# Head of a banded attention stage: one weight load in four slices, and waits placed at the uses

**Profiler page.** One profiled execution on the slowest core, in us unless ns is written; L12 is line 12 of the kernel. 1 busy time (PEld: TensorE's weight loads), 2 busy tenths in 40 slices (PEclk: granted clock), 3 DMA queues, 4 the chain that ended last, 5 costly groups with the idle time before them and its releaser, 6 DMA issues. The chain is left out here.

```text
span 2603.3 us, 36130 instructions
## 1 busy us (share of the span) xinstructions
PE 2198.1 (84%) x12629; PEld 1560.4 (60%) x12664; DVE 1411.4 (54%) x2138; ACT 1210.6 (47%) x2272; POOL 909.4 (35%) x569
## 2 busy tenths in 40 slices
PE   6989989857876788877999999999999999957672
PEld 4555656446765655546777777776777677734241
DVE  4666666545544544543555755566555655543445
ACT  3645455433325644534555555554555455422323
POOL 3524243410003201203555555544555555510101
PEclk9999999988897999998999999999999999978795
DMA  3000000010001000002111211111111111020001
GB/s 108 2 1 1 1 1 1 1 61 1 1 11 37 1 1 1 1 11 106 48 48 48 73 45 40 39 69 48 48 48 48 49 48 48 32 96 1 1 1 65
DMA packets 62367, 84.15 MB, mean 32 GB/s; under 512 B 6132, under 2 KB 41332, under 8 KB 61752
## 3 DMA queue, kind: packets, MB, share of 16 engines
q1 hardware_dynamic: 62264, 82.76, 9.4%
HBM read 74.36 MB, written 4.19 MB: 30 GB/s over the span
## 5 line engine op out<-in xcount | busy, mean ns | idle before, releaser
L1925 DVE RECIPROCAL s_inv_sums<-banks 128x512 f32<-128x512 f32 x64 | 214.7, 3355 | 342.9 <-PE banks L2038 339.5
L1799 POOL TENSOR_TENSOR s_qk_rstd<-s_mean_sq,minus_half 128x8 f32<-128x8 f32 x64 | 118.6, 1853 | 503.5 <-DVE s_mean_sq L1912 503.5
L2031 PE MATMUL banks<-s_probsT,s_v 128*128 128x512 f32 x512 | 230.2, 592 | 0.0
L1862 ACT ACTIVATE s_probsT<-banks,s_minus_bound,s_qk_rstd 128x512 f32<-128x512 f32 x256 | 177.3, 781 | 93.5 <-PE banks L200 89.5
L594 DVE TENSOR_REDUCE s_neg_max<-banks 128x1 f32<-128x512 f32 x256 | 165.3, 684 | 87.8 <-PE banks L660 86.3
L543 ACT ACTIVATE s_probsT<-banks 128x512 f32<-128x512 f32 x256 | 148.6, 600 | 81.7 <-PE banks L674 79.2
L198 PE MATMUL banks<-s_w_proj_hi,xT_hi 128*128 (+1 forms) x512 | 170.8, 334 | 2.9 <-DVE s_ctxT_lo L1973 2.9
L1833 ACT ACTIVATE s_squares<-banks 128x512 f32<-128x512 f32 x64 | 38.2, 597 | 288.9 <-PE banks L200 288.9
L2031 PEld LDWEIGHTS banks<-s_probsT,s_v 128*128 128x128 f32 x512 | 97.1, 190 | 110.0 <-issue 107.4
L1792 POOL TENSOR_TENSOR s_w_proj_lo<-s_w_proj_raw,s_w_proj_hi 128x2048 f32 (+1 forms) x33 | 152.0, 4605 | 13.9 <-ACT s_w_proj_hi L1825 13.9
L1808 POOL TENSOR_TENSOR s_probs_pair_sums<-s_probsT 128x1024 f32<-128x1024 f32 x64 | 150.9, 2359 | 7.2 <-issue 7.2
(11 more groups left out here) (409 smaller groups left out, 5907.9 us busy)
## 6 DMA issues: line engine op xcount, KB each, us to landing
s_w_proj_raw<-l1x_wq SPq DMA_DIRECT2D x33, 512.0 KB, 4.7
s_w_out_raw<-l1x_wo SPq DMA_DIRECT2D x33, 512.0 KB, 3.6
s_w_proj_raw<-l1x_wk SPq DMA_DIRECT2D x33, 256.0 KB, 4.8
s_w_proj_raw<-l1x_wv SPq DMA_DIRECT2D x33, 256.0 KB, 5.2
x_all<-x SPq DMA_DIRECT2D x4, 1024.0 KB, 12.2
s_ctxT<-ctxT SPq DMA_DIRECT2D x8, 512.0 KB, 6.0
x_cur<-x_all SPq DMA_DIRECT2D x4, 1024.0 KB, 7.8
out<-x_all SPq DMA_DIRECT2D x4, 1024.0 KB, 4.3
```

The lines of the kernel that those rows point to most:

```text
L1799: pool.tensor_tensor(rs[:, j, :, :], ms[:, j, :, :], c.mhalf[:, 0:T * HP].rearrange("p (t h) -> p t h", h=HP), ALU.pow) \
L1862: act.activation(probsT[:, h, k, :], pb.ap(("e", h, k)), ACT.Exp, bias=bound[:, 0:1], scale=rs[:, 1, k, h:h + 1]).then_inc(pb.freed(("e", ...
L1925: dve.reciprocal(inv[:, h, :], pb.ap(("sum", h))).then_inc(pb.freed(("sum", h)), 1)
L2031: mm = pe.matmul(pb.ap(("o", h)), v[:, k, h * DX:(h + 1) * DX], probsT[:, h, k, :], start=(k == 0), stop=(k == T - 1))
```

**Timings so far.**

| what | us |
|---|---|
| median of three runs (lowest to highest) | 2605.74 (2604.7 to 2606.8) |
| profiled execution: time, its span | 2605.14, 2603.3 |
| end of the third stage: four normalizations on ScalarE, from 774.09 | 2.92 |
| first instructions of the fourth stage | 777.28 |
| low part of weights, half on VectorE (128x1536), from 787.92 | 1.76 |
| first Pq of tile 0, first matmul to the end of the bias matmul | 793.32 to 798.69 |
| tables on VectorE, first to last instruction | 794.34 to 796.82 |
| weight load on SyncE, issued | 777.28 |
| keys of sequence 0: last of GpSimd's stack parts | 825.58, 0.46 long |

**Computes.**

```python
q = (x @ Wq.T + bq).reshape(B, S, 16, 32)
k = (x @ Wk.T + bk).reshape(B, S, 4, 32)
v = (x @ Wv.T + bv).reshape(B, S, 4, 32)
q, k = _rope(_rmsnorm(q, qn_w)), _rope(_rmsnorm(k, kn_w))
scores = einsum('bhqd,bhkd->bhqk', q, repeat(k, 4)) * scale
mask = (i < j) | (abs(i - j) > 64)          # causal and banded
attn = softmax(where(mask, -10000.0, scores))
out = einsum('bhqk,bhkd->bhqd', attn, repeat(v, 4)) @ Wo.T + bo
x = _layernorm(x + out)
```

**Modification.** The load becomes four transfers, one for each block of 128 input columns, each with a semaphore. ScalarE rounds each block when it has landed. GpSimd makes the low part of block 1, VectorE of blocks 0, 2 and 3. The bias row for the low part (32) is rounded first, row 0 second. TensorE no longer waits at the stage's start for GpSimd's clearing; it waits for each block at its matmuls, for the bias at the bias matmul, and for the cleared rows of kT at the first q. GpSimd clears kT after its block. ScalarE's conversion of the identity and the mask to bf16 moves from the head into Pq of tile 1, its wait for the tables to the first exponential, and VectorE no longer waits for the conversion.

```diff
--- before.py
+++ after.py
@@ -1220,9 +1220,10 @@
         def cnt(name, per=1):
             return Count(c.sem("s4_" + name), per)
 
-        weights, small = c.sem("s4_weights_loaded"), c.sem("s4_small_loaded")
+        weights, small = [c.sem(f"s4_weights{k}_loaded") for k in range(KD)], c.sem("s4_small_loaded")
         bias_in, wo_in = c.sem("s4_bias_loaded"), c.sem("s4_wo_loaded")
-        w_hi, w_lo_pool, w_lo_dve = c.sem("s4_w_hi_ready"), c.sem("s4_w_lo_first_half"), c.sem("s4_w_lo_second_half")
+        w_hi, w_lo_pool, w_lo_dve = c.sem("s4_w_hi_ready"), c.sem("s4_w_lo_by_pool"), c.sem("s4_w_lo_by_dve")
+        kT_cleared = c.sem("s4_kT_rows_cleared")
         zeros_set, q_frame = c.sem("s4_zeros_set"), c.sem("s4_q_bank_rows_cleared")
         tables = c.sem("s4_tables_ready")
         bias_hi, bias_lo = c.sem("s4_bias_hi_ready"), c.sem("s4_bias_lo_ready")
@@ -1301,7 +1302,8 @@
 
         @block.sync
         def _(sp):
-            sp.dma_start(w[:, :, :], d["l1a_wqkvT"].rearrange("(k p) n -> p k n", p=P)).then_inc(weights, 16)
+            for k in range(KD):
+                sp.dma_start(w[:, k, :], d["l1a_wqkvT"].rearrange("(k p) n -> p k n", p=P)[:, k, :]).then_inc(weights[k], 16)
             for r in (0, SB):
                 sp.dma_start(braw[r:r + 1, 0:NQKV], d["l1a_bqkv"]).then_inc(bias_in, 16)
                 sp.dma_start(braw[r:r + 1, NQKV:], d["l1a_bo"]).then_inc(bias_in, 16)
@@ -1321,12 +1323,13 @@
             pool.memset(bias[:, :].bitcast(F32), 0.0)
             pool.drain()
             pool.memset(ones[0:1, :].bitcast(F32), 1.0)
-            pool.memset(ones[SB:SB + 1, :].bitcast(F32), 1.0)
+            pool.memset(ones[SB:SB + 1, :].bitcast(F32), 1.0).then_inc(zeros_set, 1)
             pool.drain()
-            pool.memset(kT[STK:P, :, :].bitcast(F32), 0.0).then_inc(zeros_set, 1)
+            pool.wait_ge(w_hi, 2)
+            pool.tensor_tensor(w_l[:, 1, :], w[:, 1, :], w_h[:, 1, :].bitcast(F32), ALU.subtract).then_inc(w_lo_pool, 1)
             pool.drain()
-            pool.wait_ge(w_hi, 1)
-            pool.tensor_tensor(w_l[:, 0:2, :], w[:, 0:2, :], w_h[:, 0:2, :].bitcast(F32), ALU.subtract).then_inc(w_lo_pool, 1)
+            pool.memset(kT[STK:P, :, :].bitcast(F32), 0.0).then_inc(kT_cleared, 1)
+            pool.drain()
 
             for ph, b, *s in seq:
                 if ph == "C":
@@ -1362,16 +1365,13 @@
 
             for k in range(KD):
                 turned_hi(0, k)
-            act.wait_ge(weights, 16)
-            act.activation(w_h[:, :, :], w[:, :, :], ACT.Copy).then_inc(w_hi, 1)
+            for k in range(KD):
+                act.wait_ge(weights[k], 16)
+                act.activation(w_h[:, k, :], w[:, k, :], ACT.Copy).then_inc(w_hi, 1)
             act.wait_ge(bias_in, 16 * 4)
             act.wait_ge(zeros_set, 1)
-            act.activation(bias[0:1, :], braw[0:1, :], ACT.Copy)
-            act.activation(bias[SB:SB + 1, :], braw[SB:SB + 1, :], ACT.Copy).then_inc(bias_hi, 1)
-            act.wait_ge(small, 16 * 5)
-            act.activation(idb[:, :], c.ident[:, :], ACT.Copy)
-            act.activation(mask[:, :], maskf, ACT.Copy).then_inc(bf_ready, 1)
-            act.wait_ge(tables, 1)
+            for row in (SB, 0):
+                act.activation(bias[row:row + 1, :], braw[row:row + 1, :], ACT.Copy).then_inc(bias_hi, 1)
             act.wait_ge(q_frame, 1)
 
             for ph, b, *s in seq:
@@ -1379,6 +1379,10 @@
                     turned_hi(b, s[0])
                 elif ph == "Pq":
                     t = s[0]
+                    if b == 0 and t == 1:
+                        act.wait_ge(small, 16 * 5)
+                        act.activation(idb[:, :], c.ident[:, :], ACT.Copy)
+                        act.activation(mask[:, :], maskf, ACT.Copy).then_inc(bf_ready, 1)
                     act.wait_ge(*ps.full(0, ("Pq", b, t)))
                     if t >= 2:
                         act.wait_ge(*ms_ready.after(b, t - 1))
@@ -1427,6 +1431,8 @@
                 elif ph == "e":
                     h = s[0]
                     act.wait_ge(*ps.full(0, ("e", b, h)))
+                    if b == 0 and h == 0:
+                        act.wait_ge(tables, 1)
                     if h % 4 == 0 and b * NH + h >= NPB:
                         act.wait_ge(*ps.full(0, ("o", *divmod((b * NH + h - NPB) // 4, NKV), 1)))
                     act.activation(probsT[:, h % NPB, :, :].rearrange("p a n -> p (a n)")[:, 0:NBL * P],
@@ -1448,8 +1454,9 @@
             dve.memset(ps.ap(("q", 0, 0))[STK:P, :], 0.0).then_inc(q_frame, 1)
             for k in range(KD):
                 turned_lo(0, k)
-            dve.wait_ge(w_hi, 1)
-            dve.tensor_tensor(w_l[:, 2:KD, :], w[:, 2:KD, :], w_h[:, 2:KD, :].bitcast(F32), ALU.subtract).then_inc(w_lo_dve, 1)
+            for k in (0, 2, 3):
+                dve.wait_ge(w_hi, k + 1)
+                dve.tensor_tensor(w_l[:, k, :], w[:, k, :], w_h[:, k, :].bitcast(F32), ALU.subtract).then_inc(w_lo_dve, 1)
             dve.wait_ge(bias_hi, 1)
             dve.tensor_tensor(bias[SB:SB + 1, :], braw[SB:SB + 1, :], bias[SB:SB + 1, :].bitcast(F32), ALU.subtract) \
                .then_inc(bias_lo, 1)
@@ -1476,7 +1483,6 @@
             dve.drain()
             dve.tensor_scalar(bound[:, :], bound[:, :], float(HD), None, ALU.mult).then_inc(tables, 1)
             dve.wait_ge(tables, 1)
-            dve.wait_ge(bf_ready, 1)
 
             roots = 0
             for ph, b, *s in seq:
@@ -1540,8 +1546,6 @@
 
         @block.tensor
         def _(pe):
-            pe.wait_ge(zeros_set, 1)
-
             def turned(key, rows, source):
                 ps.wait_empty(pe, 0, key)
                 for t in range(T):
@@ -1552,9 +1556,12 @@
                 out = ps.ap(key)[:, 0:hi - lo]
                 ps.wait_empty(pe, 0, key)
                 for k in range(KD):
+                    if b == 0 and t == 0 and lo == 0:
+                        pe.wait_ge(*((w_lo_pool, 1) if k == 1 else (w_lo_dve, {0: 1, 2: 2, 3: 3}[k])))
                     split3(pe, out, (c.xhi[:, k, t * P:(t + 1) * P], c.xlo[:, k, t * P:(t + 1) * P]),
                            (w_h[:, k, lo:hi], w_l[:, k, lo:hi]), k == 0, False)
                 if b == 0 and t == 0:
+                    pe.wait_ge(bias_hi, 2)
                     pe.wait_ge(bias_lo, 1)
                 pe.matmul(out, ones[:, :], bias[:, lo:hi], start=False, stop=True).then_inc(ps.filled(key), 1)
 
@@ -1567,9 +1574,6 @@
                     if t == 0:
                         for k in range(KD):
                             pe.wait_ge(*ps.released(0, ("X", b, k)))
-                    if b == 0 and t == 0:
-                        pe.wait_ge(w_lo_pool, 1)
-                        pe.wait_ge(w_lo_dve, 1)
                     projected(key, b, t, 0, D)
                 elif ph == "Pk":
                     projected(key, b, s[0], D, NQKV)
@@ -1580,6 +1584,7 @@
                 elif ph == "q":
                     if s[0] == 0 and b == 0:
                         pe.wait_ge(bf_ready, 1)
+                        pe.wait_ge(kT_cleared, 1)
                     if s[0] == 0:
                         pe.wait_ge(*stacked.after(b, T))
                     if s[0] == NH // 2:
```

**After the run.** About level: a run takes 0.29% less time than it did.

The changed kernel took 2598.86 us (median of 7 runs, 2594.05 to 2599.88), the kernel before 2605.02 (7 runs beside it, 2604.48 to 2606.97): a ratio of 0.9971, 95% interval 0.9959 to 0.9983. The profiled execution took 2599.88 us, its span is 2598.1. The two medians lie 6.2 us apart; the ratio stands for 7.6 us, as far apart as the two means are, with 4.4 to 10.7 as its interval.

What follows compares the result with a forecast made beforehand. TensorE's wait for GpSimd's low weights bounds the fourth stage's head; the first projection ends 9.0 us earlier, the late mask leaves 7.9 at the first reduction: 2605.7 - 7.9 = 2597.8 us, range 2595.3 to 2601.0.

Steps and rivals of the forecast that it cites:

- The forecast of the first projection: Head of the fourth stage: the first projection to queries ends near 789.7 instead of 798.69, 9.0 us earlier.
- The step that takes 1.1 us off again: Before the first reduction: three more issues delay the mask to about 790.3, VectorE's tables wait; 7.9 us remain of 9.0.
- Everything later shifts by that amount: From the first reduction of squares to the kernel's end: all comes 7.9 us earlier, giving 2597.8 us.
- The feared way to end slower: Long TensorE-bound stretches behind: one per cent less granted clock over 1,800 us costs about 15 us; chance of slower 0.02.

**Why the prediction was nearly right, and which steps missed.**

**Main cause, shown.** The fourth stage is 7.35 us shorter (388.33 to 380.98 us from its first transfer to that of the next stage), because its first projection ends 8.98 us earlier, 12.43 instead of 21.41 us after the stage opens. Before, that projection stood 8.71 us behind one chain: the whole weight matrix landed, rounded in one instruction of 2.75 us, its low part subtracted by GpSimd in 4.99 us. With the weights whole again and every other part of the change kept, the projection ended at 20.25 us, the stage was 0.30 us shorter than before, and the kernel took 2604.74 us. With the slices kept and only the turning of x late again, it ended at 16.07, the stage was 3.97 us shorter, and the kernel took 2601.0. The slices are the cause, and the earlier turning of x pays through them. At the last low part of the keys, which TensorE waits for before it turns them, the earlier turning without the slices brought 0.97 us, the slices without the earlier turning 4.75, and both 8.29. (Both kernels kept the new order of the bias rows and the moved waits; these, put back alone, cost 0.66 us there.) It is the rounding and the subtraction in slices that pay, more than the four transfers: with one transfer again and the slices kept, 7.15 of the 8.29 us were left, the stage was 6.93 us shorter than before, and the kernel took 2599.18 us. Without slices the wait only grows (10.73 us for GpSimd); without the early turning ScalarE is not free when the first slices land.

**The forecast of the first projection (9.0 us earlier) was met, with two errors that cancelled.** Slice 0 was expected about 6.3 us after the opening and came at 6.2; the low bias row at 11.4 and came at 10.9; the end of the projection at 12.4 and came at 12.43. In between, GpSimd's slice 1 was forecast for about 8.7 us and the matmul that needs it began at 7.79 (the subtraction began at 5.9 us and took 1.87, not 2.0 to 2.5); from there to the end the forecast left 3.7 us, and the ten matmuls took 4.64 at the low clock. The mechanism, a projection that starts with its first slice and runs at the low clock, was right; that the end was met to a few hundredths of a microsecond was luck.

**The step that takes 1.1 us off again was wrong in its cause.** The prediction said that the mask would land late, about 13 us after the opening, and VectorE's tables would wait for it, so that the first reduction came only 7.9 us earlier. The mask took 5.1 us to land instead of 8.2, and the tables began right behind the bias row, at 11.0. VectorE then stood idle for 1.62 us. The reduction came 8.33 us earlier and not 8.98 because TensorE ran half of the first projection to keys and values at the low clock as well, 0.50 of full speed until 13.7 us: from the end of the first projection to the reduction it was 2.65 us instead of 2.00. With redundant transposes put into TensorE's waits ahead of the first and the second slice the granted clock stayed at 1.00, that distance was 1.97 us, and the reduction came 9.89 us earlier than in the kernel before. By luck the sum was near the truth with the wrong term in it.

**"Everything later shifts by that amount" failed by about 1 us.** Up to the keys it held (8.33 us at the reduction, 8.29 there). At the end of the stage 7.35 us stood. The loss falls where TensorE turns the keys and queries and starts the projection of the next sequence. The first 8 us from the start of the last low part of the keys read (PEclk is TensorE's granted clock) in the kernel before:

```profile
core 0: us, PE busy (x) PEld busy (x) DVE busy (x) ACT busy (x) POOL busy (x), PEclk, DMA share, GB/s
825.58:833.58 8.00, 6.58 (x26) 5.49 (x28) 2.24 (x4) 5.87 (x10) 0.59 (x3) 0.59 0.01 2
```

in a second profile of it:

```profile
827.45:835.45 8.00, 6.58 (x26) 5.51 (x28) 2.23 (x4) 5.87 (x10) 0.59 (x3) 0.60 0.01 2
```

in the changed kernel:

```profile
818.85:826.85 8.00, 6.57 (x23) 5.45 (x25) 2.24 (x4) 5.87 (x10) 0.59 (x3) 0.50 0.01 2
```

and in the one with the transposes in its waits:

```profile
814.52:822.52 8.00, 6.58 (x27) 5.48 (x29) 2.24 (x4) 5.87 (x10) 0.59 (x3) 0.62 0.01 2
```

The second exponential of the stage, before and in the changed kernel:

```profile
836.25 1.02 ACT L1432 ACTIVATE s_probsT<-banks,s_minus_bound 128x896 f32<-128x896 f32 x1
```

```profile
830.22 1.02 ACT L1438 ACTIVATE s_probsT<-banks,s_minus_bound 128x896 f32<-128x896 f32 x1
```

The granted clock is 0.50 against 0.59 and 0.60, three matmuls fewer are done, and the second exponential comes 0.70 us later (11.37 instead of 10.67 us after that mark); the kernel with the transposes reads 0.62 and needs no longer from that mark to the end of the stage than before (339.85 us; before 340.03, changed 340.97). All eight traces fall in line:

| kernel | granted clock, first 8 us from the mark | second exponential, us from it | stage's end, us from it |
|---|---|---|---|
| changed | 0.50 | 11.37 | 340.97 |
| turning of x late again | 0.51 | 11.31 | 340.81 |
| weights whole again | 0.54 | 11.06 | 340.70 |
| bias order and small waits back | 0.54 | 11.02 | 340.69 |
| one transfer, slices kept | 0.58 | 10.75 | 340.25 |
| before | 0.59 | 10.67 | 340.03 |
| before, second profile | 0.60 | 10.64 | 340.06 |
| changed, transposes in the waits | 0.62 | 10.51 | 339.85 |

The lower the clock, the more is lost, and earliness isn't what lowers it: the kernel with the weights whole, only 0.97 us early at the mark, loses 0.39 us, and the one with the transposes, 9.87 us early, nothing. That the clock takes the 0.7 us is read from these rows; what sets the moment of its rise stays open. The other quarter microsecond falls later, in a stretch that reads 0.76 instead of 0.83, and was not tried alone. Behind the stage the changed kernel needed 0.6 us more than before (1438.28 against 1437.69 to the end of the span), which no experiment took apart.

**The feared way to end slower did not come.** The prediction put it at 2613 us, by a lower clock over the last 1,800 us. The clock did move against the change, but for a few microseconds at a time, and it cost 0.65 us ahead of the first reduction and 0.70 behind the keys; over the whole span it is 0.942 in both.

**The time.** 7.9 us were forecast; the medians differ by 6.2 and the ratio stands for 7.6 (4.4 to 10.7), so the forecast of 2597.8 us was 1.1 us too low. About half of that is the stage, which gave 7.35 us and not 7.9; the rest is within what executions of one kernel differ by: two profiles of the kernel before opened the stage at 777.28 and 779.25 us, with nothing changed ahead of it. Why the changed kernel's runs spread over 5.8 us, where those of before spread over 2.5, stays open.

Two statements of the Trainium skill bear on this. "TensorE: Matmul & The Clock Gate", section "Wait — 56ns, not 53.3ns?", gives the start-to-start of matmuls of 512 columns as 426.7 ns at the low clock and 215.7 ns at the high one. The trace agrees at the low one (0.43 us between starts at a granted clock of 0.50) and lies a little above at the high one (0.23). "GPSIMD Engine Reference", section "Specifications", says that GpSimd's SBUF interfaces are shared with VectorE, with contention where VectorE reads two inputs from SBUF. The trace agrees: the bias row's subtraction took 3.95 us beside GpSimd's two-slice subtraction, 4.59 with the weights whole again, and 1.48 in the changed kernel, where GpSimd's was over. In the first two it ended 1.35 and 1.34 us after GpSimd's had, almost its whole length alone, as if it had stood still until then.

**What to carry to other kernels.**

A first matmul that waits for load, rounding and subtraction of a whole matrix can start after a quarter of it, but only if what else feeds it (here the turned x, on the same ScalarE) is early too: test the two together, since the slices alone kept 4.75 and the early feed alone 0.97 us of 8.29. Slice the work behind the load first: one transfer with the slices kept cost only 0.42 us of the stage. Give the slower engine one slice, as here GpSimd, whose half of the matrix took 4.99 us and whose slice took 1.87; how best to share them was not tried. After such a change look at the granted clock behind the new, shorter waits, because the work behind them may run at the low clock, as 5.93 us of it did here, and compare traces from the start of the stage, not of the span.

**What was not expected of the hardware.**

- In the changed kernel the first slice's matmuls ran at a granted clock of 0.95 although TensorE had been idle for 2.50 us before them, and it fell to 0.50 for the next 5.93 us although TensorE had then waited only 0.66 us more and was busy throughout. Redundant transposes in these waits kept it at 1.00 and shortened the stage by 2.70 us; they put the first slice off by 0.36 us and the second, on which the chain hangs, not at all.
- A transfer issued later landed sooner. Before, the mask was issued 3.62 us after the weights and took 8.2 us; in the changed kernel it was issued 4.87 us after the first slice and took 5.1, and so landed about 1.8 us earlier in the stage (10.0 instead of 11.8 us after the opening; 10.6 in the second profile of before, where it took 7.0). It goes with the split of the weight load. The mask took 5.1 or 5.2 us in the four traces with four transfers and 7.0 to 8.2 in the four with one, among them the changed kernel with one transfer and its slices kept, whose line stands below. Why the split helps the transfers behind it stays open.

```profile
s_probsT<-window_mask SPq DMA_DIRECT2D x1, 256.0 KB, 8.1
```
